# An attention kernel with products made ahead at the ends of units: the products in pieces and in another place, and half of a transposition made there too

## The chip, the core and the metric

The kernel runs on one core of one Trainium2 chip. The metric is the device time of one execution, in microseconds (us); lower is better. The time of a kernel is the median of several executions, and the profiled execution is one more with a time of its own.

A core has engines with a queue each, which run side by side and wait for one another on semaphores: TensorE (PE, matrix products; PEld are its weight loads), ScalarE (ACT), VectorE (DVE), GpSimd (POOL) and SyncE (SP, which issues most DMAs). Products land in PSUM, here held as four tiles of 128 x 1024 f32, `slot[0]` to `slot[3]`.

## What is computed

The input x is 4 batches of 2048 tokens with 256 features. Cut to what matters:

```python
xn = layernorm(x)                       # no gain, no offset
# first half of the features: attention on xn itself
x1 = layernorm(xh + mha(xh, wq1, ...), g1, be1)          # xh = xn[:, :, :128]
# the same half, smoothed along the tokens (Holt: a level and a trend)
nl = alpha * xt + (1 - alpha) * (level + trend)
nt = beta * (nl - level) + (1 - beta) * trend
x2 = layernorm(xsh + mha(xsh, wq2, ...), g2, be2)        # xsh = smoothed half
y  = concatenate([x1, x2])
attn = layernorm(y + relu(y @ w_ff1.T + b_ff1) @ w_ff2.T + b_ff2, g_ff, be_ff)
ffn  = relu(xn @ W1 + b1) @ W2 + b2                      # the second network, on xn
out  = x + attn + ffn
```

`mha` is attention with 8 heads of 16 features over all 2048 tokens.

## The kernel before

The five engines have a program each, written out in the order in which its queue runs it. There are four batches. A batch is a **prologue** (normalised x transposed, projected to queries, keys and values, for both branches), **attention**, and the **nets** (the first network and the result). Batch b + 1's prologue stands between batch b's attention and batch b's nets.

**Attention** (PE L1651 to L1763) runs 16 units per batch: 2 branches x 4 chunks of 512 queries x 2 groups of 4 heads. A unit has 16 key tiles (`kt`), and a key tile has two score products (`scores`, L1661, 8 matmuls of 32 columns of the array each, into `slot[0]` and `slot[1]` in turn), two exponentials on ScalarE (L818, 128 x 1024 each, one for each score product), and one product with the values (`values`, L1679, into `slot[2]`). The scores run three exponentials ahead (`AHEAD` = 3). A score product waits until the exponential two before its own has read its slot (`exp_done`), so no more than two wait in PSUM. In this text e0, e1, ... are the exponentials of the unit that comes next, and S0, S1, ... their score products: S0 stands in key tile 14 of the old unit, S1 and S2 around the values of key tile 15, and in the first key tile of the new unit S3 and S4 stand ahead of its first values. Those wait until VectorE has read the old unit's sums out of `slot[2]` (`evict`, L936, semaphore `o_read`).

`slot[3]`, called `side`, holds in turn all other products of attention: the second network in 8 halves, one for two units. The even unit makes the hidden layer in four parts (`hidden_part`, L1449 and L1446, the first at key tile 1), the odd unit the second layer (`second_out_part`, L1475 and L1472, key tiles 1 to 12). VectorE reads these (`hidden_pair` L987, `second_tile` L1011).

Between them, at the ends of odd units and in all batches but the last, `side` also holds **products made ahead for the next batch**, whose x is normalised in units 3, 5, 7 and 9:

- after units 3, 5, 7, 9 (`STATE_UNITS`): the state of the smoothing at the end of one chunk. `local_state_ahead` (L1697) is 4 matmuls of 128 rows x 38 columns, `next_state_ahead` (L1701) one of 2 x 2. VectorE copies the result (`states_ahead`, L1251 and L1253).
- after units 11, 13 (`SMOOTH_UNITS`): the smoothed values of one chunk. `smooth_ahead` (L1706) is 4 matmuls of 128 x 128, `carried_ahead` (L1710) one of 38 x 128 with 512 columns. VectorE copies them (`smoothed_ahead`, L1258).

`late_pieces` starts the first of them at key tile 14 (`AHEAD_KT`), behind S0; `early_piece` ends them in key tile 15, between S1 and the values. The first hidden part of the next unit waits in `hidden_free` for VectorE's copies (`ahead_saved`, with the counts of `AHEAD_SAVED`).

In the **prologue** of batches 1 to 3 the other half of the features is transposed by `turned((2, 3))` on PE: two slots of 8 transpositions each (L1499). ScalarE rounds each slot to f16 (`turned_rest`, L737), and VectorE takes the remainder (`split_turned_rest`, L1121), before it goes on to split the keys and queries of the second branch (L1137), whose parts SP then writes to DRAM (L517).

## Time and profile before

| what | value |
|---|---|
| median of 3 runs | 2489.43 us (2487.16 to 2490.48) |
| the profiled execution, its own time | 2484.1 us |
| its span on the core | 2482.5 us |
| busy: PE, ACT, DVE, POOL | 94%, 88%, 61%, 15% of the span |
| chain that ended last, by engine | ACT 64%, PE 19%, issue 8%, DVE 4%, DMA 2% |
| L818 ACT, the exponentials | 2048 of them, 1990.4 us busy |
| L1661 PE, the scores | 831.6 us busy |
| L1679 PE, the values | 1076.1 us busy |

The profile is one execution. "Busy" of PE counts every stretch in which a product is in the array, so that short products which overlap count once. A row of the timeline has the start in us from the start of the span, how long the group took, the engine, the line, what is written and read, the count, and in brackets how long the engine sat idle before it and for whom. PE records each f32 matmul twice, so that `x8` of L1697 is 4 matmuls. The chain is followed back from the last instruction, and says on which engine the time went. In the view by window a row has the stretch and its length, then busy time and count of PE, PEld, DVE, ACT and POOL, the granted clock of PE as a share of full speed, and DMA.

### The profile page before, as it was taken

The page shows a single profiled execution, that of the slowest core. Times are in us where ns is not written, and L with a number is a line of the kernel's source. Part 1 is how long each engine was busy: PE and PEld are TensorE (multiplying, and loading weights), DVE is VectorE, ACT ScalarE, POOL GpSimd, SP SyncE. Part 2 cuts the span into 40 slices and gives each one's busy share as a digit, 9 for nine tenths or more (in the row PEclk, how much of TensorE's full clock was granted, in tenths as well). Part 3 has the DMA queues.
Part 4 walks back from the last instruction along what each step waited for, and adds up shares of the span by engine and source line. Part 5 has one row for each costly group of instructions (what it writes and reads, how often), then busy time and mean ns, then how long its engine had stood idle before and what let it go on. Part 6 is the DMA issues. An engine that isn't in the chain of part 4 may idle for free.

```text
span 2482.5 us, 118006 instructions
## 1 busy us (share of the span) xinstructions
PE 2325.3 (94%) x54599; PEld 1080.0 (44%) x54599; DVE 1516.6 (61%) x3340; ACT 2177.7 (88%) x2424; POOL 382.2 (15%) x375
## 2 busy tenths in 40 slices
PE   6899999998999999999999999999999999999997
PEld 4333343345634343334663334333465333333355
DVE  6355555568755555556774555555677555556567
ACT  5899999995499999999559999999856999999953
POOL 1200110003510010000441002000054000200143
PEclk9999999999999999999999999999999999999998
DMA  8100110006110021000611003000161000300001
GB/s 227 56 21 21 46 42 16 8 8 131 52 46 21 21 55 21 12 8 7 131 52 46 20 21 64 12 12 8 41 114 53 12 12 16 60 12 12 8 14 61
DMA packets 49876, 99.22 MB, mean 40 GB/s; under 512 B 7888, under 2 KB 32464, under 8 KB 48992
## 3 DMA queue, kind: packets, MB, share of 16 engines
q1 hardware_dynamic: 42880, 76.92, 11.4%
q0 software_dynamic: 6496, 14.69, 3.4%
q8 instruction: 428, 7.01, 1.2%
q14 instruction: 72, 0.59, 0.1%
HBM read 57.45 MB, written 34.08 MB: 37 GB/s over the span
## 4 chain that ended last, share of the span: by engine, by line
ACT 64%; PE 19%; issue 8%; DVE 4%; DMA 2%; POOL 1%; SPq 0%; DVEq 0%; ACTq 0%; POOLq 0%
ACT p_sb L818 42%; ACT area L818 21%; PE slot L1813 5%; PE slot L1793 5%; PE slot L1679 4%; PE slot L1661 2%; POOL p_sb L673 1%; DVE p_sb L1137 1%; DMA m_dram<-negmax_t 1%; ACT area L833 1%; ACT p_sb L834 1%; DMA part_dram<-p_sb 1%; PE slot L1773 1%; PE slot L1697 0%; DVE rden L953 0%
## 5 line engine op out<-in xcount | busy, mean ns | idle before, releaser
L818 ACT ACTIVATE p_sb<-slot 128x1024 f32<-128x1024 f32 x1360 | 1305.2, 1076 | 17.0 <-PE slot L1661 16.5
L1661 PE MATMUL slot<-q_st,k_st 50*32 50x512 f16 x16384 | 831.6, 381 | 89.8 <-ACT p_sb L818 48.1
L818 ACT ACTIVATE area<-slot 128x1024 f32<-128x1024 f32 x688 | 685.2, 1074 | 36.8 <-PE slot L1661 36.4
L1679 PE MATMUL slot<-p_sb,v_sb 64*32 64x512 f32 x10880 | 713.9, 590 | 0.0
L1661 PEld LDWEIGHTS slot<-q_st,k_st 50*32 50x32 f16 x16384 | 232.0, 89 | 891.7 <-ACT p_sb L818 571.8
L1679 PE MATMUL slot<-area,v_sb 64*32 64x512 f32 x5504 | 362.2, 591 | 2.3 <-ACT area L818 2.3
L1011 DVE SCALAR_TENSOR_TENSOR second<-slot,second 128x256 f32<-128x256 f32 x64 | 27.0, 421 | 407.5 <-PE slot L1472 407.5
L987 DVE TENSOR_REDUCE hid_one<-slot 128x256 f32<-128x512 f32 x256 | 164.8, 685 | 131.1 <-PE slot L1446 126.0
L1679 PEld LDWEIGHTS slot<-p_sb,v_sb 64*32 64x32 f32 x10880 | 189.7, 106 | 47.5 <-issue 6.3
L1813 PE MATMUL slot<-wf_parts,p_sb 128*128 128x256 f16 x1536 | 178.6, 274 | 11.0 <-POOL p_sb L673 11.0
L936 DVE TENSOR_REDUCE o_sb<-slot 128x512 f32<-128x1024 f32 x64 | 78.4, 1225 | 175.5 <-PE slot L1679 175.5
L1793 PE MATMUL slot<-area,wf_parts 128*128 128x512 f16 x768 | 171.3, 383 | 2.7 <-DVE area L1037 2.4
L673 POOL TENSOR_TENSOR p_sb<-area,p_sb 128x512 f16<-128x512 f32 x128 | 150.3, 1176 | 106.8 <-ACT p_sb L834 101.8
L1813 PEld LDWEIGHTS slot<-wf_parts,p_sb 128*128 128x128 f16 x1536 | 148.8, 98 | 39.8 <-POOL p_sb L673 17.7
L653 POOL TENSOR_TENSOR resid<-resid,con 128x1024 f32<-128x1024 f32 x16 | 37.9, 2368 | 817.9 <-DVEq L1027 817.9
L1449 PE MATMUL slot<-xt_parts,w_parts 64*32 64x512 f16 x4096 | 159.7, 376 | 0.2 <-DVE hid_one L987 0.2
L1475 PE MATMUL slot<-w_parts,hid_parts 64*32 64x512 f16 x4096 | 159.0, 375 | 0.0
L496 POOL DMA_DIRECT2D k_st<-part_dram x48 | 24.2, 509 | 807.9 <-PE slot L1679 807.1
L833 ACT ACTIVATE area<-slot,bf_grown 128x512 f32<-128x512 f32 x128 | 87.9, 687 | 59.4 <-PE slot L1793 45.8
L1446 PE MATMUL slot<-xt_parts,w_parts 64*32 64x256 f16 x4096 | 127.9, 269 | 0.0
L953 DVE RECIPROCAL rden<-den 128x256 f32<-128x256 f32 x64 | 112.2, 1753 | 5.6 <-DVE hid_parts L999 0.5
L1793 PEld LDWEIGHTS slot<-area,wf_parts 128*128 128x128 f16 x768 | 74.0, 99 | 93.8 <-ACT p_sb L834 3.9
(148 smaller groups left out, 2341.0 us busy)
## 6 DMA issues: line engine op xcount, KB each, us to landing
part_dram<-p_sb SPq DMA_DIRECT2D x16, 1024.0 KB, 4.1
xn<-x SPq DMA_DIRECT2D x16, 512.0 KB, 4.2
second<-x SPq DMA_DIRECT2D x32, 256.0 KB, 3.2
ffn_dram<-second SPq DMA_DIRECT2D x32, 256.0 KB, 2.1
area<-ffn_dram SPq DMA_DIRECT2D x16, 512.0 KB, 5.0
out<-area SPq DMA_DIRECT2D x15, 512.0 KB, 3.2
k_st<-part_dram SPq DMA_DIRECT2D x24, 256.0 KB, 12.6
k_st<-part_dram POOLq DMA_DIRECT2D x48, 128.0 KB, 3.7
```

The costliest lines, as they stand in the source:

```text
L673: pool.tensor_tensor(h_lo[:, m, :], h_one[:, m % 2, :], h_hi[:, m, :], ALU.subtract).then_inc(hid_ready, 1)
L818: act.activation(ring[n % RING], slot[n % 2][:, :], ACT.Exp, scale=0.25 / GROW ** 2).then_inc(exp_done, 1)
L833: act.activation(h_one[:, m % 2, :], bank, ACT.Relu, bias=bf_grown[:, m:m + 1])
L953: step(dve.reciprocal(rden[:, cols], den[:, cols]))
L987: dve.tensor_reduce(hid_one[:, z, :], both, AX.X, ALU.add).then_inc(hid2_read, 1)
L1446: mm = pe.matmul(out_[:, 0:HALF_TOK], w1_lo[rows_of(r), f, at:at + ROW], xt_hi[rows_of(r), f, tok], start=False, stop=(phase == 1), skip_g ...
L1449: mm = pe.matmul(out_, w1_hi[rows_of(r), f, at:at + ROW], xt_parts[rows_of(r), :, f, tok], start=(f == 0 and phase == 0), stop=(phase == 1 ...
L1475: mm = pe.matmul(out_, hid_hi[rows_of(r), m, at:at + ROW], w2_parts[rows_of(r), :, m, :], start=(m == 0 and phase == 0), stop=(phase == 1) ...
L1661: mm = pe.matmul(slot[n % 2][ROW * j:ROW * (j + 1), r * CHUNK:(r + 1) * CHUNK], k_st[rows_, pair, at:at + ROW], q_st[rows_, pair, c_ * CHU ...
L1679: mm = pe.matmul(o_banks[ROW * j:ROW * (j + 1), r * CHUNK:(r + 1) * CHUNK], v_flat[rows_of(r), a, kt, at:at + ROW], ring[n % RING][rows_of ...
L1793: mm = pe.matmul(slot[m // 2 % 2][:, (m % 2) * CHUNK:(m % 2 + 1) * CHUNK], w[:, k, m * P:(m + 1) * P], src[:, k * CHUNK:(k + 1) * CHUNK], ...
L1813: mm = pe.matmul(bank[:, t * D:(t + 1) * D], src[:, m, t * P:(t + 1) * P], w[:, m, :], start=(m == 0 and r == 0), stop=(m == HB - 1 and r ...
```

## The change

- The products made ahead for units 3, 5, 7 and 9 (states) are no longer at key tiles 14 and 15. They stand as one block behind the first values of the next unit: `between_units` makes the 4 matmuls, `ahead_ends` the last.
- The smoothed values (after units 11 and 13) are made in columns of 128: one matmul of each kind at key tile 14, one of each at key tile 15, and two of each in the block behind the next unit's first values. The matmul of 512 columns is now four of 128.
- New: at key tiles 14 and 15 of units 5 and 7 (`TURN_UNITS`) PE transposes a chunk of the other half of the next batch's features into the upper half of `side`, 2 transpositions at each (`turn_ahead`). VectorE rounds the chunk and takes the remainder (`turned_ahead`). With both chunks, the first of the two slots in the prologue is no longer needed: there `turned((3,))` makes 8 transpositions instead of 16, ScalarE rounds one slot, and VectorE splits one.
- VectorE copies what was made ahead after `evict` instead of before it: after units 3, 9, 11 and 13 behind `second_sums`, and after 5 and 7 between `evict` and `second_sums`.

The diff, cut to its core:

```diff
-STATE_UNITS, SMOOTH_UNITS, AHEAD_KT = [3, 5, 7, 9], [11, 13], 14
-AHEAD_SAVED = {3: 2, 5: 4, 7: 6, 9: 7, 11: 8, 13: 9}
+STATE_UNITS, SMOOTH_UNITS, TURN_UNITS, AHEAD_KT = [3, 5, 7, 9], [11, 13], [5, 7], 14
+AHEAD_SAVED = {3: 2, 5: 5, 7: 8, 9: 9, 11: 10, 13: 11}
+AHEAD_MADE = {3: 1, 5: 3, 7: 5, 9: 6, 11: 7, 13: 8}
...
+                def turned_ahead(b, k):
+                    tok = slice(k * CHUNK, (k + 1) * CHUNK)
+                    dve.wait_ge(ahead_made, AHEAD_MADE[SMOOTH_UNITS[-1]] * b + AHEAD_MADE[TURN_UNITS[k]] - 1)
+                    step(dve.tensor_scalar(xt_hi[:, 1, tok], side[:, CHUNK:2 * CHUNK], X_GROW, None, ALU.mult))
+                    step.settle()
+                    dve.scalar_tensor_tensor(xt_lo[:, 1, tok], side[:, CHUNK:2 * CHUNK], X_GROW, xt_hi[:, 1, tok], ALU.mult, ALU.subtract)\
+                        .then_inc(ahead_saved, 1)
...
                         if n % 2 == 0:
+                            if next_norm and n - 1 in TURN_UNITS:
+                                turned_ahead(b, TURN_UNITS.index(n - 1))
+                                states_ahead(b, STATE_UNITS.index(n - 1))
                             if n > 0:
                                 second_sums()
+                            if next_norm and n - 1 in STATE_UNITS and n - 1 not in TURN_UNITS:
+                                states_ahead(b, STATE_UNITS.index(n - 1))
+                            if next_norm and n - 1 in SMOOTH_UNITS:
+                                smoothed_ahead(b, SMOOTH_UNITS.index(n - 1))
+                            if n > 0:
                                 invert(0)
...
-                        turned((2, 3))
+                        turned((3,))
...
-                        if unit in AHEAD_SAVED and b < B - 1 and kt == AHEAD_KT + 1:
-                            ahead_ends(unit)
...
+                    def turn_ahead(k, part):
+                        pe.wait_ge(normed, CHUNKS * (b + 1) + k + 1)
+                        for t in (2 * part, 2 * part + 1):
+                            mm = pe.transpose(side[:, CHUNK + t * P:CHUNK + (t + 1) * P], xn[:, CT * k + t, DH:D], ident)
+                        if part:
+                            mm.then_inc(ahead_made, 1)
...
+                    def between_units(unit):
                         if unit in STATE_UNITS:
+                            side_read(unit)
                             local_state_ahead(STATE_UNITS.index(unit))
                         else:
-                            smooth_ahead(SMOOTH_UNITS.index(unit))
+                            k = SMOOTH_UNITS.index(unit)
+                            smooth_ahead(k, 2)
+                            smooth_ahead(k, 3)
+                            carried_ahead(k, 2)
...
-                        if unit in AHEAD_SAVED and b < B - 1 and kt == AHEAD_KT:
-                            ahead_products(unit)
+                        if unit in TURN_UNITS + SMOOTH_UNITS and b < B - 1 and kt >= AHEAD_KT:
+                            ahead_products(unit, kt - AHEAD_KT)
+                        if unit - 1 in AHEAD_SAVED and b < B - 1 and kt == 0:
+                            ahead_ends(unit - 1)
...
                             if kt == 0:
                                 values(unit, kt)
+                                if unit - 1 in AHEAD_SAVED and b < B - 1:
+                                    between_units(unit - 1)
```

How the order of the instructions changes is shown at three places. In the rows, L1661 and L1679 of before are L1674 and L1692 of after.

PE at the end of unit 5, before. The first row shown is S0; L1697 and L1701 are the state's products.

```order
L1661 MATMUL slot<-q_st,k_st 32x512 x8
L1697 MATMUL slot<-xn,con 38x128 x4
L1661 MATMUL slot<-q_st,k_st 32x512 x8
L1701 MATMUL slot<-state,con 2x128
L1679 MATMUL slot<-p_sb,v_sb 32x512 x8
L1661 MATMUL slot<-q_st,k_st 32x512 x24
L1679 MATMUL slot<-area,v_sb 32x512 x8
L1661 MATMUL slot<-q_st,k_st 32x512 x8
```

The same place after. L1729 are the new transpositions, L1711 and L1715 the state's products.

```order
L1674 MATMUL slot<-q_st,k_st 32x512 x8
L1729 MATMUL slot<-con,xn 128x128 x2
L1674 MATMUL slot<-q_st,k_st 32x512 x8
L1692 MATMUL slot<-p_sb,v_sb 32x512 x8
L1674 MATMUL slot<-q_st,k_st 32x512 x8
L1729 MATMUL slot<-con,xn 128x128 x2
L1674 MATMUL slot<-q_st,k_st 32x512 x16
L1692 MATMUL slot<-area,v_sb 32x512 x8
L1711 MATMUL slot<-xn,con 38x128 x4
L1715 MATMUL slot<-state,con 2x128
L1674 MATMUL slot<-q_st,k_st 32x512 x8
```

The state's products have moved from both sides of S1 to behind the unit's first values and ahead of S5 (the row after L1715), and the transpositions stand behind S0 and S2.

PE at the end of unit 11, before. The first row is S0, L1706 makes the smoothed values and L1710 adds what is carried into the chunk.

```order
L1661 MATMUL slot<-q_st,k_st 32x512 x8
L1706 MATMUL slot<-con,xn 128x128 x4
L1661 MATMUL slot<-q_st,k_st 32x512 x8
L1710 MATMUL slot<-con,state 128x512
L1679 MATMUL slot<-p_sb,v_sb 32x512 x8
L1661 MATMUL slot<-q_st,k_st 32x512 x24
L1679 MATMUL slot<-area,v_sb 32x512 x8
```

The same place after, from S0 on; L1719 and L1723 are the two kinds of product.

```order
L1674 MATMUL slot<-q_st,k_st 32x512 x8
L1719 MATMUL slot<-con,xn 128x128
L1723 MATMUL slot<-con,state 128x128
L1674 MATMUL slot<-q_st,k_st 32x512 x8
L1692 MATMUL slot<-p_sb,v_sb 32x512 x8
L1674 MATMUL slot<-q_st,k_st 32x512 x8
L1719 MATMUL slot<-con,xn 128x128
L1723 MATMUL slot<-con,state 128x128
L1674 MATMUL slot<-q_st,k_st 32x512 x16
L1692 MATMUL slot<-area,v_sb 32x512 x8
L1719 MATMUL slot<-con,xn 128x128 x2
L1723 MATMUL slot<-con,state 128x128 x2
```

One matmul of each kind stands behind S0 and behind S2, and two of each behind the first values and ahead of S5.

VectorE at the end of unit 5, before: L1016 is the last step on the odd unit's network, L1251 and L1253 the copies of the state, L936 `evict`, L946 to L948 `second_sums`.

```order
L1016 TENSOR_TENSOR second<-second,con 128x256
L1251 COPY state<-slot 6x128
L1253 COPY state<-slot 2x128
L936 TENSOR_REDUCE o_sb<-slot 128x512
L946 STREAM_SHUFFLE rden<-o_sb 128x512
L948 SCALAR_TENSOR_TENSOR den<-rden,con,den 128x512
L953 RECIPROCAL rden<-den 128x256
```

The same place after: L1259 and L1261 are `turned_ahead`, L1252 and L1254 the copies, L937 `evict`.

```order
L937 TENSOR_REDUCE o_sb<-slot 128x512
L1259 TENSOR_SCALAR xt_parts<-slot 128x512
L1261 SCALAR_TENSOR_TENSOR xt_parts<-slot,xt_parts 128x512
L1252 COPY state<-slot 6x128
L1254 COPY state<-slot 2x128
L947 STREAM_SHUFFLE rden<-o_sb 128x512
L949 SCALAR_TENSOR_TENSOR den<-rden,con,den 128x512
L954 RECIPROCAL rden<-den 128x256
```

`evict` now comes first, then the transposed chunk, then the copies of the state, and `second_sums` stands behind them all.

## Rows read from the trace of the kernel before

**Rows 1.** Busy time by window: attention of batch 1 and of batch 3.

```profile
677.00:1163.00 486.00, 463.88 (x12842) 193.00 (x12841) 272.77 (x672) 474.45 (x513) 40.71 (x50) 1.00 0.10 26
1893.00:2370.00 477.00, 453.84 (x12772) 184.57 (x12769) 273.68 (x588) 472.12 (x512) 41.68 (x50) 1.00 0.09 22
```

**Rows 2.** Timeline, batch 0, end of unit 3, PE and ACT.

```profile
189.35 0.40 PE L1661 MATMUL slot<-q_st,k_st 50*32 50x512 f16 x8
...
189.68 1.07 PE L1697 MATMUL slot<-xn,con 128*38 128x128 f32 x8
189.82 1.14 ACT L818 ACTIVATE p_sb<-slot 128x1024 f32<-128x1024 f32 x1
...
190.68 0.41 PE L1661 MATMUL slot<-q_st,k_st 50*32 50x512 f16 x8
...
191.02 0.38 PE L1701 MATMUL slot<-state,con 2*2 2x128 f32 x2
...
191.32 1.09 PE L1679 MATMUL slot<-area,v_sb 64*32 64x512 f32 x16
...
192.68 1.94 ACT L818 ACTIVATE p_sb<-slot 128x1024 f32<-128x1024 f32 x2 [0.49 <-PE slot L1661]
...
196.39 3.89 ACT L818 ACTIVATE p_sb<-slot 128x1024 f32<-128x1024 f32 x4
```

**Rows 3.** Timeline, batch 0, end of unit 11, PE and ACT.

```profile
430.04 1.16 PE L1706 MATMUL slot<-con,xn 128*128 128x128 f32 x8
430.18 1.14 ACT L818 ACTIVATE area<-slot 128x1024 f32<-128x1024 f32 x1
...
431.13 0.41 PE L1661 MATMUL slot<-q_st,k_st 50*32 50x512 f16 x8
...
433.87 3.77 ACT L818 ACTIVATE p_sb<-slot 128x1024 f32<-128x1024 f32 x4 [1.24 <-PE slot L1661]
```

**Rows 4.** Timeline, batch 3 (nothing made ahead), end of unit 3, PE and ACT.

```profile
2015.19 0.40 PE L1661 MATMUL slot<-q_st,k_st 50*32 50x512 f16 x8
...
2015.67 3.88 ACT L818 ACTIVATE p_sb<-slot 128x1024 f32<-128x1024 f32 x4
...
2015.94 0.41 PE L1661 MATMUL slot<-q_st,k_st 50*32 50x512 f16 x8 [0.35 <-ACT area L818]
...
2018.69 0.41 PE L1661 MATMUL slot<-q_st,k_st 50*32 50x512 f16 x8 [0.51 <-ACT p_sb L818]
...
2018.91 1.04 PE L1679 MATMUL slot<-p_sb,v_sb 64*32 64x512 f32 x16
2019.32 2.06 ACT L818 ACTIVATE area<-slot 128x1024 f32<-128x1024 f32 x2
...
2019.78 0.40 PE L1661 MATMUL slot<-q_st,k_st 50*32 50x512 f16 x8
...
2021.33 1.02 ACT L818 ACTIVATE p_sb<-slot 128x1024 f32<-128x1024 f32 x1
```

**Rows 5.** Timeline, PE, end of batch 0's attention and the prologue's first transpositions.

```profile
552.06 1.09 PE L1679 MATMUL slot<-area,v_sb 64*32 64x512 f32 x16 [0.56 <-ACT area L818]
...
553.08 1.97 PE L1499 MATMUL slot<-con,xn 128*128 128x128 f32 x16
```

**Rows 6.** Groups by line and form, VectorE: the copies of what was made ahead.

```profile
L1258 DVE COPY area<-slot 128x512 f32<-128x512 f32 x6 | 4.2, 692 | 17.9 <-PE slot L1710 17.9
L1251 DVE COPY state<-slot 6x128 f32<-6x128 f32 x12 | 3.4, 283 | 25.9 <-PE slot L1701 25.9
```

**Rows 7.** Timeline, prologue of batch 1: the second half's splits, and SP's issue.

```profile
576.13 2.35 DVE L1121 SCALAR_TENSOR_TENSOR xt_parts<-slot,xt_parts 128x1024 f16<-128x1024 f32 x2
...
576.74 1.11 ACT L757 ACTIVATE p_sb<-slot,con 128x1024 f16<-128x1024 f32 x1 [0.70 <-PE slot L1562]
...
578.39 1.27 DVE L1137 SCALAR_TENSOR_TENSOR p_sb<-slot,con,p_sb 128x1024 f16<-128x1024 f32 x1
...
585.65 0.92 SPq L517 DMA_DIRECT2D part_dram<-p_sb  x2
```

More of the change, by code:

```diff
@@ L733, in turned_rest @@
                     def turned_rest():
-                        for i in range(2):
+                        for i in range(2) if before is None else (1,):
                             use = order.turn[2 + i]
@@ L1116, in split_turned_rest @@
                     def split_turned_rest():
-                        for i in range(2):
+                        for i in range(2) if before is None else (1,):
                             use = order.turn[2 + i]
@@ L1494, in free, with transpose8 @@
                         pe.wait_ge(work_read, w0 + j + 1)
-                    def transpose8(j, src):
+                    def transpose8(j, uses, src):
                         free(j)
@@ L1504, in turned @@
                             pe.wait_ge(normed, CHUNKS * b + 2 * (j % 2) + 2)
-                            transpose8(order.turn[j], lambda t: xn[:, 8 * (j % 2) + t, (j // 2) * DH:(j // 2 + 1) * DH])
+                            transpose8(order.turn[j], 2 if before is not None and j == 3 else 1, lambda t: xn[:, 8 * (j % 2) + t, (j // 2) * DH:(j // 2 + 1) * DH])
                     states = slot[0 if b else order.state % 4]
@@ L1637, in prologue @@
                     for i in range(2):
-                        transpose8(order.back + i, lambda t: xt[1][:, (8 * i + t) * P:(8 * i + t + 1) * P])
+                        transpose8(order.back + i, 1, lambda t: xt[1][:, (8 * i + t) * P:(8 * i + t + 1) * P])
                     maxima(1)
@@ L1702, in next_state_ahead @@
                             .then_inc(ahead_made, 1)
-                    def smooth_ahead(k):
-                        for t in range(CT):
-                            pe.matmul(side[:, t * P:(t + 1) * P], xn[:, CT * k + t, 0:DH], holt[:, 0:P],
-                                      start=(t == 0), stop=False, skip_group_check=True)
-                    def carried_ahead(k):
-                        pe.matmul(side[:, 0:CHUNK], state[:, k, :], holt_carry, start=False, stop=True, skip_group_check=True)\
-                            .then_inc(ahead_made, 1)
@@ L1713, in ahead_products, with smooth_ahead, carried_ahead @@
-                    def ahead_products(unit):
-                        pe.wait_ge(net2_read, HT * (HALVES * b + unit // 2 + 1))
+                    def smooth_ahead(k, t):
+                        pe.matmul(side[:, t * P:(t + 1) * P], xn[:, CT * k + t, 0:DH], holt[:, 0:P],
+                                  start=(t == 0), stop=False, skip_group_check=True)
+                    def carried_ahead(k, t):
+                        return pe.matmul(side[:, t * P:(t + 1) * P], state[:, k, :], holt_carry[:, t * P:(t + 1) * P],
+                                         start=False, stop=True, skip_group_check=True)
@@ new lines, in turn_ahead, with ahead_products @@
+                    def turn_ahead(k, part):
[4 more added lines that the diff above has]
+                            mm.then_inc(ahead_made, 1)
+                    def ahead_products(unit, part):
+                        if part == 0:
+                            side_read(unit)
+                        if unit in TURN_UNITS:
+                            turn_ahead(TURN_UNITS.index(unit), part)
+                        else:
+                            k = SMOOTH_UNITS.index(unit)
+                            smooth_ahead(k, part)
+                            carried_ahead(k, part)
```

20 lines of the change are left out of this document (10 added, 10 removed).

## The prediction

> **What bounds the kernel now.** I read the chain first: 64% of the span is ScalarE, nearly all of it the exponentials of L818, so attention runs at ScalarE's pace. Then the view by window [rows 1], to see whether that pace is kept: in batch 1's attention ScalarE is busy for 474.45 of 486 us, in batch 3's, where nothing is made ahead, for 472.12 of 477. So about 11.6 against 4.9 us of it are idle, and the granted clock is 1.00 and 0.99, no part of the difference. Then the timeline at the ends of odd units, which shows where.
>
> In the quiet end [rows 4] four exponentials take from 2015.67 to 2019.32, 0.91 us each. A score product reaches its exponential 0.48 us after its start (2015.19 to 2015.67). S5 starts at 2019.78, and e5 is due 0.91 behind 2019.32, at 2020.23, so S5 has no time to spare. S1 has a little: 2015.94 and 0.48 make 2016.42, and e1 is due at 2016.58, so 0.16. S2, like S0, has none, since e0 started exactly 0.48 behind S0. The reader is to see that PE is almost as full as ScalarE: a product of more than some 0.5 us between two scores stops the exponentials.
>
> **What the products made ahead cost now.** After unit 3 of batch 0 [rows 2] from e0 to e6 are 6.57 us (189.82 to 196.39); in the quiet end [rows 4] they are 5.66 (2015.67 to 2021.33). The end costs 0.91. At e2 the loss was 1.03 (2.86 less two steps of 0.915); 0.12 comes back, because the quiet end itself loses 0.18 at e6, which a late ScalarE doesn't. After unit 11 [rows 3] e0 to e2 take 3.69, a loss of 1.86, with the same return 1.74. In three batches with four ends of the first kind and two of the second this is 3 x (4 x 0.91 + 2 x 1.74) = 21.4 us. Rows 1 say the same: 6.7 us more of idle per batch. That is the most the change can win in attention.
>
> **Part 1, the block behind the first values.** It stands between S4 and S5, together with the values, and S5 has nothing to spare. PE runs its products in order, so what the block lasts, S5 is late. The idle time of PE at this place, 0.51 us ahead of S4 [rows 4], lies in front of the values and can't be used by a block behind them. Way in: the values go over to scores in 0.87 (2018.91 to 2019.78, [rows 4]) and to whole-array products in 1.02 (552.06 to 553.08, [rows 5]), so 0.15. Four matmuls of L1697 up to the next scores: 1.00; L1701 up to the next product: 0.30 [rows 2]. Both contain a way out, which now is needed once; I take one off at the size of the way in, 0.15. That makes 0.15 + 1.00 + 0.30 - 0.15 = 1.30 us, between 1.0 (both ways free) and 1.45. S6 and the rest follow as in the quiet end. So each of the four state ends costs 1.30 instead of 0.91: +0.39. The two products stood apart before, and each found some slack ahead of its scores; as one block they find none.
>
> **Part 2, the smoothed values.** The block is 0.15 + 1.09 (430.04 to 431.13, [rows 3]) = 1.24: four matmuls of 128 columns again. Ahead of it come two pieces. A piece is half of those four: (1.09 - 0.15) / 2 + 0.15 = 0.62, and it starts 0.33 behind its scores (189.35 to 189.68 in rows 2), so S1 comes 0.95 behind S0. In the quiet end it is 0.75 [rows 4]. It is 0.20 late, e1 takes 0.16 of that, but the values and S2 behind it are 0.20 late with none to spare. The second piece, behind S2, makes S3 0.20 late, of which e3 feels 0.04; S4 waits for its slot anyway. Together 1.24 + 0.20 + 0.01 = 1.45 instead of 1.74: -0.29 for each of two ends. The gain is that the 512-column matmul no longer stands ahead of S2.
>
> **Part 3, the transpositions in units 5 and 7.** Two of them behind S0 and two behind S2. Sixteen take 1.97 [rows 5], at most 0.12 each, so 0.33 + 0.24 + 0.15 = 0.72 from S0 to S1, under the quiet 0.75: nothing. If they cost what a piece of part 2 does, it is 0.20 in each of 6 ends.
>
> Here the trace is to be held against a rule. A product of another shape than the 64 x 32 tiles starts 0.33 behind its scores [rows 2], values start 0.22 behind theirs [rows 4]; with the 0.15 above, a visit to the whole array pays 0.11 to 0.15 to get in, and as much out. The Trainium skill, TensorEngine Tiling (Array Packing), Key Properties, says that a change of tiling mode drains the engine; by that rule, the trace agrees. It speaks against this change: the visits go from 12 in a batch to 14 (units 3 and 9 have one instead of two, the other four have three), by that count alone some 2 x 0.26 x 3 = 1.6 us more.
>
> VectorE: `turned_ahead` is two steps of 128 x 512. The nearest row has 0.69 [rows 6], so 1.5 us with the gap, done about when the state's products are. The first hidden part waits for the copies. In the time of rows 4, S5 starts at 2019.78 + 1.30 = 2021.08, S6 1.09 later, and the hidden part at 2022.4. The state's two copies of 0.28 each [rows 6] start about when S5 does and end near 2021.9, 0.5 us ahead; the smoothed copy of 0.69 ends some 0.4 ahead. I cost both at nothing. If this cover goes, everything of PE waits, the next scores included.
>
> **Part 4, the prologue.** PE makes 8 transpositions instead of 16, but the second slot's start waits for VectorE as before, and the projections behind it for the maxima: nothing. VectorE has one L1121 instead of two: 2.35 / 2 = 1.18 us less [rows 7]. L1137 behind it could start at 577.2, but needs ScalarE's L757, done at 576.74 + 1.11 = 577.85. So it starts at 577.9 instead of 578.39: 0.5 us. SP's store of these parts (585.65) follows VectorE, and the nets wait for that store. So 0.5 us, three times: -1.5. Bounds: 0 (SP or PE decides) and 1.2 each.
>
> **The sum.** 3 x (4 x 0.39 - 2 x 0.29) = +2.9 in attention, -1.5 in the prologues: +1.4 us. Against the profiled execution's 2484.1 this is 2485.5; the median of the runs shown is 2489.43, 5.3 above it, and the forecast stands on that: 2490.8. Its own range: with the block at 1.0, 18 x 0.3 = 5.4 less, 2485.4; with the block at 1.45, turned pieces at 0.20 and nothing in the prologue 2.7 + 1.2 + 1.5 more, 2496.2.
>
> **Rivals.** A change under 0.2%, 5 us, is about what can't be told from none.
> (a) Part of the block is hidden after all: PE's idle 0.51 us at the boundary does count, as when `evict` lets the values go earlier or the scores' slack is larger than I read it. Then a state end costs 0.79 and a smoothed one 0.94: 3 x (-4 x 0.12 - 2 x 0.80) = -6.2, with the prologue -7.7: 2481.7. For it: 0.51 us is really idle. Against: it lies before the values. 14%.
> (b) The whole block is hidden and all 21.4 go: 2466.5. Against it speaks that S5 has no slack. 5%.
> (c) Slower: the way from the values' tiles into the whole array and back costs more than the one row of rows 5 shows, since those transpositions load other weights than the 38- and 128-column products do. It decides from 0.2 us per end more than in my sum (18 ends, 3.6 us); at 0.3 it is +5.4: 2496.2. For it: two more visits per batch, and no slack where they stand. Against: rows 2 and 3 price the ways within 0.04 of each other. 17%.
> (d) The prologue gains nothing, because what VectorE saves is not what the store waits for: 2492.3. 15%.
>
> **How the numbers follow.** The forecast has 49%. Faster by over 0.2%: (a), (b) and the forecast's edge, 20%. Slower: (c) and the edge of (d), 20%. Within 0.2%: 60%. The range leaves out (b) and the far end of (c): 2481 to 2497.
>
> **What would show it.** Right: at the ends of units 3 to 9 no stall at e1 and e2, and one of about 1.3 us at e5; after units 11 and 13 about 0.2 at e2 and 1.2 at e5; L1137's first step of the prologue 0.5 us earlier against L1154. Wrong: a stall at e5 under 0.9 ((a), (b)) or over 1.5 (c); the first hidden part (L1449 of before) waiting for VectorE; a stall at e2 after units 5 and 7. ScalarE's idle time in attention of batch 1 should stay within 1 or 2 us of today's 11.6.

## Result and profile after

| | before | after |
|---|---|---|
| median of the runs | 2488.30 us (10 runs, 2485.60 to 2490.48) | 2496.05 us (10 runs, 2491.05 to 2501.19) |
| ratio | 1 | 1.0031, 95% interval 1.0021 to 1.0042 |
| profiled execution | 2484.10 us | 2491.05 us |

The change makes the kernel slower, by 7.7 us between medians and 6.9 between the profiled executions. The forecast was 1.4 more, 2490.8 us. The time is 5 above that and inside the range of 2481 to 2497. But at 0.31% it is beyond the 0.2% within which the prediction put it with 60%; for slower than that it had 20%.

The end of unit 3 in batch 0 of the kernel after, timeline of ScalarE and then of TensorE (start, busy time, engine, line, operation, in brackets the idle time before). They answer to [rows 2] and [rows 4]; L819, L1674, L1692, L1711 and L1715 were L818, L1661, L1679, L1697 and L1701. In the first view e0 to e3 are the row at 189.95, e4 starts at 193.60 and e5 at 195.95; in the second the block of L1711 and L1715 stands ahead of S5 at 195.47.

```profile
189.95 3.89 ACT L819 ACTIVATE p_sb<-slot 128x1024 f32<-128x1024 f32 x4
193.60 1.15 ACT L819 ACTIVATE area<-slot 128x1024 f32<-128x1024 f32 x1
195.95 1.02 ACT L819 ACTIVATE area<-slot 128x1024 f32<-128x1024 f32 x1 [1.20 <-PE slot L1674]
197.03 1.94 ACT L819 ACTIVATE p_sb<-slot 128x1024 f32<-128x1024 f32 x2
```

```profile
192.97 0.41 PE L1674 MATMUL slot<-q_st,k_st 50*32 50x512 f16 x8 [0.51 <-ACT p_sb L819]
193.20 1.04 PE L1692 MATMUL slot<-p_sb,v_sb 64*32 64x512 f32 x16
194.17 1.06 PE L1711 MATMUL slot<-xn,con 128*38 128x128 f32 x8
195.17 0.38 PE L1715 MATMUL slot<-state,con 2*2 2x128 f32 x2
195.47 0.41 PE L1674 MATMUL slot<-q_st,k_st 50*32 50x512 f16 x8
```

No stall at e1 and e2 any more, one at e5. From e0 (189.95) to e6 (197.03) are 7.08 us, 1.42 over the quiet 5.66; before it was 0.91. The block starts 0.97 behind the values, where the next scores follow after 0.87: 0.10 of way in. From its start to S5 are 1.30 us, 1.00 for the four matmuls of L1711 and 0.30 for the one of L1715. Together 1.40, and S5 is that late.

After unit 5, with the transposed chunk, ScalarE's timeline reads:

```profile
250.41 2.06 ACT L819 ACTIVATE area<-slot 128x1024 f32<-128x1024 f32 x2
252.24 2.97 ACT L819 ACTIVATE p_sb<-slot 128x1024 f32<-128x1024 f32 x3
256.42 1.02 ACT L819 ACTIVATE p_sb<-slot 128x1024 f32<-128x1024 f32 x1 [1.20 <-PE slot L1674]
```

e0 to e4 follow one another without a stall, and e5 waits for the block. From S0 to S1, with two transpositions between them, are 0.75 us (249.94 to 250.69), as in the quiet end.

The end of unit 11, the same two views, answering to [rows 3] (L1719 and L1723 were L1706 and L1710):

```profile
432.63 2.20 ACT L819 ACTIVATE area<-slot 128x1024 f32<-128x1024 f32 x2
434.88 1.02 ACT L819 ACTIVATE p_sb<-slot 128x1024 f32<-128x1024 f32 x1
436.05 1.94 ACT L819 ACTIVATE p_sb<-slot 128x1024 f32<-128x1024 f32 x2 [0.15 <-PE slot L1674]
438.91 1.02 ACT L819 ACTIVATE p_sb<-slot 128x1024 f32<-128x1024 f32 x1 [0.93 <-PE slot L1674]
439.99 1.02 ACT L819 ACTIVATE area<-slot 128x1024 f32<-128x1024 f32 x1
```

```profile
432.16 0.40 PE L1674 MATMUL slot<-q_st,k_st 50*32 50x512 f16 x8
432.49 0.49 PE L1719 MATMUL slot<-con,xn 128*128 128x128 f32 x2
432.90 0.48 PE L1723 MATMUL slot<-con,state 38*128 38x128 f32 x2
433.32 0.41 PE L1674 MATMUL slot<-q_st,k_st 50*32 50x512 f16 x8
...
437.15 0.71 PE L1719 MATMUL slot<-con,xn 128*128 128x128 f32 x4
437.79 0.71 PE L1723 MATMUL slot<-con,state 38*128 38x128 f32 x4
438.43 0.41 PE L1674 MATMUL slot<-q_st,k_st 50*32 50x512 f16 x8
```

e0 to e6 are 7.36, 1.70 over the quiet end; before 1.74. A piece of two products puts S1 1.16 behind S0 (432.16 to 433.32), not 0.95: each of its two products, which differ in shape, takes 0.41 to 0.42. The block, 437.15 to 438.43, lasts 1.28.

The window of batch 1's attention, against [rows 1] (columns: window, its length, busy time and instructions of PE, PEld, DVE, ACT, POOL, then the granted clock, DMA share, GB/s), with two short windows of the prologue ahead of batch 2:

```profile
678.00:1164.00 486.00, 465.94 (x12848) 192.24 (x12854) 273.72 (x675) 474.24 (x512) 40.74 (x50) 1.00 0.09 26
```

```profile
1182.00:1185.00 3.00, 1.07 (x16) 0.90 (x16) 2.71 (x4) 0.73 (x1) 0.00 (x0) 1.00 0.64 257
1185.70:1188.70 3.00, 3.00 (x13) 1.83 (x12) 2.36 (x3) 1.02 (x1) 0.00 (x0) 0.51 0.84 335
```

11.8 us of ScalarE are idle in attention, as before 11.6: at this grain the view doesn't show a difference of 2 us, since the edges of the window lie elsewhere (it holds 512 instructions of ScalarE here, 513 before). The last row shows what nobody had looked for. Three microseconds of the prologue ran at a granted clock of 0.51, the lower of TensorE's two levels (1.2 GHz). TensorE's timeline there, and the same place one batch earlier, where the clock stayed up:

```profile
1182.78 1.07 PE L1597 MATMUL slot<-k_diag,p_sb 128*128 128x128 f16 x16 [1.27 <-ACT p_sb L758]
1185.48 1.71 PE L1512 MATMUL slot<-con,xn 128*128 128x128 f32 x8 [1.64 <-DVEq L1141]
1186.98 1.91 PE L1571 MATMUL slot<-hid_parts,con 128*128 128x512 f16 x4
1188.69 0.83 PE L1575 MATMUL slot<-hid_parts,con 128*128 128x512 f16 x2
```

```profile
576.24 1.07 PE L1512 MATMUL slot<-con,xn 128*128 128x128 f32 x8 [1.63 <-DVEq L1141]
577.51 1.02 PE L1571 MATMUL slot<-hid_parts,con 128*128 128x512 f16 x4 [0.21 <-DVE negmax L1155]
578.38 0.59 PE L1575 MATMUL slot<-hid_parts,con 128*128 128x512 f16 x2
```

In the kernel before the same place reads:

```profile
571.21 1.07 PE L1584 MATMUL slot<-k_diag,p_sb 128*128 128x128 f16 x16 [1.27 <-ACT p_sb L757]
572.48 1.06 PE L1499 MATMUL slot<-con,xn 128*128 128x128 f32 x8 [0.21 <-DVEq L1140]
573.91 1.06 PE L1499 MATMUL slot<-con,xn 128*128 128x128 f32 x8 [0.37 <-DVEq L1140]
```

Before, TensorE lay idle for 0.21 and 0.37 us. With one half of the transpositions gone it lies idle for 1.6 in one piece, and then the matmuls may come slower (1186.98 to 1188.69 is 1.71 for what takes 0.87 at 577.51).

The prologue of batch 1, VectorE, answering to [rows 7], and ahead of it the row of before from which the lead is counted; L1155 was L1154:

```profile
573.86 2.36 DVE L1154 TENSOR_REDUCE negmax<-slot 128x64 f32<-128x1024 f32 x2
```

```profile
576.19 2.36 DVE L1155 TENSOR_REDUCE negmax<-slot 128x64 f32<-128x1024 f32 x2
578.54 1.22 DVE L1122 SCALAR_TENSOR_TENSOR xt_parts<-slot,xt_parts 128x1024 f16<-128x1024 f32 x1
580.21 2.72 DVE L1138 SCALAR_TENSOR_TENSOR p_sb<-slot,con,p_sb 128x1024 f16<-128x1024 f32 x2 [0.45 <-ACT p_sb L758]
```

L1138 starts 4.02 behind L1155, before 4.53 (573.86 to 578.39): 0.51 earlier. From the last exponential of one attention to the first of the next are 126.92 us here, 127.40 before. But ahead of batches 2 and 3 of this execution, where the clock fell, they are 128.18 and 128.23.

### The profile page after: what moved, and what is told of

Its sections match the earlier page's. It is cut to its first block, busy times and chain, and to the rows that moved or that the text cites. A ratio compares the mean times of both kernels' runs of the same rounds, so it can differ in the third digit from the quotient of the medians.

```text
span 2489.4 us, 118099 instructions
## 1 busy us (share of the span) xinstructions
PE 2333.8 (94%) x54635; PEld 1082.2 (43%) x54635; DVE 1520.8 (61%) x3349; ACT 2175.6 (87%) x2421; POOL 382.7 (15%) x375
## 4 chain that ended last, share of the span: by engine, by line
ACT 65%; PE 18%; issue 8%; DVE 5%; DMA 3%; POOL 2%; SPq 0%; DVEq 0%; ACTq 0%; POOLq 0%
ACT p_sb L819 42%; ACT area L819 21%; PE slot L1850 5%; PE slot L1830 4%; PE slot L1692 3%; PE slot L1674 2%; POOL p_sb L674 2%; DVE p_sb L1138 1%; DMA part_dram<-p_sb 1%; DMA m_dram<-negmax_t 1%; ACT p_sb L835 1%; ACT area L834 1%; PE slot L1711 0%; PE slot L1810 0%; DVE rden L954 0%
## 5 line engine op out<-in xcount | busy, mean ns | idle before, releaser
L819 ACT ACTIVATE p_sb<-slot 128x1024 f32<-128x1024 f32 x1360 | 1307.4, 1080 | 21.1 <-PE slot L1674 19.9
L1674 PE MATMUL slot<-q_st,k_st 50*32 50x512 f16 x16384 | 837.6, 381 | 84.3 <-ACT p_sb L819 43.8
L819 ACT ACTIVATE area<-slot 128x1024 f32<-128x1024 f32 x688 | 687.1, 1078 | 38.6 <-PE slot L1674 37.6
L1692 PE MATMUL slot<-p_sb,v_sb 64*32 64x512 f32 x10880 | 714.3, 589 | 0.1
L1674 PEld LDWEIGHTS slot<-q_st,k_st 50*32 50x32 f16 x16384 | 231.6, 89 | 880.0 <-ACT p_sb L819 558.2
L1692 PE MATMUL slot<-area,v_sb 64*32 64x512 f32 x5504 | 362.1, 590 | 2.5 <-ACT area L819 2.3
L1692 PEld LDWEIGHTS slot<-p_sb,v_sb 64*32 64x32 f32 x10880 | 191.9, 106 | 41.1 <-issue 1.0
L937 DVE TENSOR_REDUCE o_sb<-slot 128x512 f32<-128x1024 f32 x64 | 78.4, 1225 | 209.7 <-PE slot L1692 209.7
```

Of the source, the lines that this page charges most:

```text
L819: act.activation(ring[n % RING], slot[n % 2][:, :], ACT.Exp, scale=0.25 / GROW ** 2).then_inc(exp_done, 1)
L1674: mm = pe.matmul(slot[n % 2][ROW * j:ROW * (j + 1), r * CHUNK:(r + 1) * CHUNK], k_st[rows_, pair, at:at + ROW], q_st[rows_, pair, c_ * CHU ...
L1692: mm = pe.matmul(o_banks[ROW * j:ROW * (j + 1), r * CHUNK:(r + 1) * CHUNK], v_flat[rows_of(r), a, kt, at:at + ROW], ring[n % RING][rows_of ...
```

## The experiments

S0 to S6 are the scores and e0 to e6 the exponentials around a unit's end. Lengths "over the quiet end" are e0 to e6 less 5.66, all 12 state ends or all 6 smoothed ones within 0.02 of the number given. Ratios are to the kernel before. Diffs are against the changed kernel unless another is named.

**Which part costs: the states' block alone.** The smoothed values as in the kernel before, no transposed chunks, VectorE's copies as in the change.

```diff
-STATE_UNITS, SMOOTH_UNITS, TURN_UNITS, AHEAD_KT = [3, 5, 7, 9], [11, 13], [5, 7], 14
+STATE_UNITS, SMOOTH_UNITS, TURN_UNITS, AHEAD_KT = [3, 5, 7, 9], [11, 13], [], 14
...
-                        if unit - 1 in AHEAD_SAVED and b < B - 1 and kt == 0:
+                        if unit - 1 in STATE_UNITS and b < B - 1 and kt == 0:
                             ahead_ends(unit - 1)
...
```

> Only the states' products are moved (one block behind the next unit's first values, VectorE's copies behind evict); no transposed chunks, smoothed values as before. Theory P (the place and the changes of mode inside the block): each of 12 state ends costs 1.42 us instead of 0.91 by the two traces, so 12 x 0.51 = 6.1 us more than before, ratio 1.0025, with a stall of about 1.4 at e5 and none at e1 and e2. Rival Q (the loss comes with the transposed chunks and VectorE's two new steps): within 2 us of before, ratio 1.000 to 1.001.

Measured: 2495.03 us, ratio 1.0022 (1.0013 to 1.0032); state ends 1.42 over the quiet one. The block at its new place is the loss: 12 x 0.51 = 6.1 us more than before, 5.5 by the ratio. Chunks and pieces are not needed for it.

**Without the transposed chunks.**

```diff
-STATE_UNITS, SMOOTH_UNITS, TURN_UNITS, AHEAD_KT = [3, 5, 7, 9], [11, 13], [5, 7], 14
+STATE_UNITS, SMOOTH_UNITS, TURN_UNITS, AHEAD_KT = [3, 5, 7, 9], [11, 13], [], 14
...
-                        for i in range(2) if before is None else (1,):
+                        for i in range(2):
...
-                        turned((3,))
+                        turned((2, 3))
```

> The changed kernel without the transposed chunks (the prologue again makes both slots). P: 6.1 more in the state ends and 6 x 0.04 less in the smoothed ones, so 5.8 us above before, ratio 1.0024, and 1 to 1.5 us above what the changed kernel's attention and prologues would give, which shows what the chunks are worth. Q: back at before, ratio 1.000.

Measured: 2496.50 us, ratio 1.0029 (1.0017 to 1.0041). The 1.5 us that the chunks should bring (0.0006) don't show: the changed kernel with them is at 1.0031, 0.0002 the other way. The intervals alone would still allow them.

**The smoothed values alone in pieces.**

```diff
...
-                        if unit - 1 in AHEAD_SAVED and b < B - 1 and kt == 0:
+                        if unit - 1 in SMOOTH_UNITS and b < B - 1 and kt == 0:
                             ahead_ends(unit - 1)
```

(The states' products stand at key tiles 14 and 15 again, and there are no transposed chunks.)

> Only the smoothed values are made in pieces as in the changed kernel; states as before, no transposed chunks. P: an end with pieces costs 1.70 instead of 1.74, so 6 x 0.04 = 0.3 us less than before, ratio 0.9999, with stalls of about 0.26, 0.16, 0.26 and 1.03 at e1, e2, e3 and e5. The sum in the prediction had 1.45 per end, 1.7 us less. Q: no difference either.

Measured: 2491.01 us, ratio 1.0003 (0.9994 to 1.0012); smoothed ends 1.70. The pieces give back what the block takes, and no more.

**The same block one place earlier.** Between S3 and S4, where TensorE waits for a slot anyway, instead of behind the values.

```diff
...
                                 values(unit, kt)
+                            elif unit - 1 in AHEAD_SAVED and b < B - 1:
+                                between_units(unit - 1)
+                                ahead_ends(unit - 1)
...
-                                if unit - 1 in AHEAD_SAVED and b < B - 1:
-                                    between_units(unit - 1)
```

> The changed kernel, with the block moved across one score product and the first values: it stands between S3 and S4 instead of behind the first values. P: between S3 and S4 PE has 0.70 us with nothing to do, so of the block (about 1.4 and 1.4 us) only 0.7 delays S4 and what follows: a state end costs 0.7 instead of 1.42, a smoothed one about 1.35 instead of 1.70; 12 x 0.7 + 6 x 0.35 = 10.5 us less than the changed kernel, 2 to 4 us less than before, ratio 0.998 to 0.999. Rival R (the block costs what it lasts, wherever it stands, as the chip loses the time to the changes of mode): as the changed kernel, ratio 1.003.

Measured: 2488.29 us, ratio 0.9993 (0.9984 to 1.0002), 9 us under the changed kernel by the ratios; state ends 0.73, as expected, smoothed ends 1.54, where 1.35 was expected. TensorE's timeline at the end of unit 3, batch 0, behind the row of S3 in the quiet end of the kernel before:

```profile
2017.77 0.41 PE L1661 MATMUL slot<-q_st,k_st 50*32 50x512 f16 x8 [0.34 <-ACT p_sb L818]
```

```profile
191.32 0.41 PE L1674 MATMUL slot<-q_st,k_st 50*32 50x512 f16 x8 [0.34 <-ACT p_sb L819]
191.66 1.07 PE L1711 MATMUL slot<-xn,con 128*38 128x128 f32 x8
192.66 0.38 PE L1715 MATMUL slot<-state,con 2*2 2x128 f32 x2
192.96 0.41 PE L1674 MATMUL slot<-q_st,k_st 50*32 50x512 f16 x8
```

The block is as long as in the changed kernel. In the quiet end S4 comes 0.92 us behind S3 (2017.77 to 2018.69), here 1.64 (191.32 to 192.96): it is 0.72 late, and the other half of the block lies in time in which TensorE had nothing to do. So the slack in front of the values is real and that behind them nil. The smoothed ends gain only 0.16, since there the second piece makes S3 late, and that already took some of the slack.

**What a change of shape inside the block costs.** The last product gets the shape of the four ahead of it; the next state is not computed.

```diff
...
-                        pe.matmul(side[0:2, 0:P], carry_state, state[0:2, k, :], start=False, stop=True, skip_group_check=True)\
+                        pe.matmul(side[0:HOLT_ROWS, 0:P], holt_local[:, 0, :], xn[:, CT * k, 0:DH], start=False, stop=True, skip_group_check=True)\
```

> As the changed kernel, but the last product of each states' block (2 x 2 by 128) is replaced by a fifth one of the shape of the four ahead of it (38 rows of output, 128 columns), so that the block has no change of shape inside; the next state is not computed. Theory P (a change of shape inside the whole array costs about 0.15 as well): the block takes 0.11 + 5 x 0.213 + 0.15 = 1.3 us and the state end is 1.3 to 1.35 over the quiet one instead of 1.42. Theory Q (only the ways between the 64 x 32 tiles and the whole array cost, the rest of the excess is matmul time): five equal matmuls take as long as before, 1.41 to 1.45, and the state end stays at 1.42 or more.

Measured: one execution, state ends 1.33 instead of 1.42. TensorE's timeline, end of unit 3:

```profile
193.20 1.06 PE L1711 MATMUL slot<-xn,con 128*38 128x128 f32 x8
194.10 0.38 PE L1715 MATMUL slot<-xn,con 128*38 128x128 f32 x2
194.41 0.41 PE L1674 MATMUL slot<-q_st,k_st 50*32 50x512 f16 x8
```

Four matmuls up to the fifth take 0.90 now, 1.00 with the change of shape behind them: going from a product on 128 rows and 38 columns of the array to one on 2 and 2 costs 0.10 us. The fifth takes 0.30 to 0.31 up to the scores whatever its shape. The trace says how many rows and columns a product uses, not in which mode the array runs it, so whether this is a change of mode too isn't shown.

**Spread over the slack.** From the version with the block between S3 and S4, without chunks: one product behind S0, one behind S2, the rest between S3 and S4, the carried smoothed values as one 512-column product.

```diff
-                        if unit in TURN_UNITS + SMOOTH_UNITS and b < B - 1 and kt >= AHEAD_KT:
+                        if unit in AHEAD_SAVED and b < B - 1 and kt >= AHEAD_KT:
                             ahead_products(unit, kt - AHEAD_KT)
...
-                        if unit in TURN_UNITS:
-                            turn_ahead(TURN_UNITS.index(unit), part)
+                        if unit in STATE_UNITS:
+                            local_state_ahead(STATE_UNITS.index(unit), (part,))
                         else:
...
+                            smooth_ahead(SMOOTH_UNITS.index(unit), part)
```

> The products laid where PE was read to have room, and none behind the first values. State ends: the first local product behind S0, the second behind S2, the last two and the next state's product between S3 and S4. Smoothed ends: the first two products behind S0 and S2, the other two and one carried product of 512 columns between S3 and S4; no transposed chunks. Theory P (a visit costs its matmuls, 0.21 each, about 0.11 to get in and 0.15 at each later change of shape, and only what exceeds the idle time of PE at its place is lost): one local product behind S0 is 0.47 with both ways, about the piece of rows 7's kind that fits; between S3 and S4 the state's three last about 0.84 against 0.70 idle, so some 0.15 lost, and the state end is 0.2 to 0.4 over the quiet one, where before it was 0.91. The smoothed block lasts 0.11 + 0.43 + 0.15 + 0.85 = 1.5, so 0.8 lost, 0.8 to 1.1 over the quiet end, before 1.74. In sum 3 x (4 x 0.6 + 2 x 0.8) = 12 us less than before, 2475 to 2481. Theory Q (the time goes with the number of visits: three per end instead of two): 18 more visits at 0.26 cost 4.7 us, and the kernel is no faster than the version with the block between S3 and S4, 2488 or more.

Measured: 2478.49 us, ratio 0.9963 (0.9950 to 0.9977), faster than both kernels; state ends 0.29, smoothed ends 1.12. TensorE at the end of unit 3:

```profile
188.49 0.40 PE L1674 MATMUL slot<-q_st,k_st 50*32 50x512 f16 x8
188.81 0.41 PE L1711 MATMUL slot<-xn,con 128*38 128x128 f32 x2
189.23 0.41 PE L1674 MATMUL slot<-q_st,k_st 50*32 50x512 f16 x8
...
191.40 0.63 PE L1711 MATMUL slot<-xn,con 128*38 128x128 f32 x4
191.96 0.38 PE L1715 MATMUL slot<-state,con 2*2 2x128 f32 x2
192.27 0.41 PE L1674 MATMUL slot<-q_st,k_st 50*32 50x512 f16 x8
```

S1 comes 0.74 behind S0, as in the quiet end. By ends this is 3 x (4 x 0.62 + 2 x 0.62) = 11.2 us less than before; the ratio says 9.2. Three visits per end cost less here than two in the kernel before or one in the changed kernel, since most of their time fits their places.

**The chunks again.** Four kernels. First the block between S3 and S4 without chunks (diff as in the second experiment):

> The version with the block between S3 and S4, and without the transposed chunks. It tells what these chunks bring by themselves. Theory P (they cost nothing in attention and bring 0.5 us in each prologue): state ends stay at 0.73 over the quiet one, smoothed ends at 1.54, the undisturbed stretch between two attentions is 127.4 instead of 126.9, and the kernel takes 1.5 us more than the version with them, whose ratio was 0.9993: 0.9999. Theory Q (the chunks cost somewhere else what they bring, or more, since the changed kernel with them was not faster than without): ratio 0.9985 to 0.9993.

Measured: 2484.39 us, ratio 0.9984 (0.9974 to 0.9993). With the chunks it was 0.9993, so it is faster without them, not slower. Then the spread version with chunks (in units 5 and 7 they take the places behind S0 and S2):

```diff
...
+                            local_state_ahead(STATE_UNITS.index(unit), range(CT) if unit in TURN_UNITS else (2, 3))
```

> The spread version with the transposed chunks put back in units 5 and 7; there the transpositions take the places behind S0 and S2, so the five products of the state stand together between S3 and S4. Theory P (the room is used once: what fits behind S0 and S2 for nothing can be the chunks or the state's products, not both): the ends of units 5 and 7 are 0.73 over the quiet one instead of 0.29, 6 x 0.44 = 2.6 us, the prologues give back 1.5, so it is 1.1 us above the spread version, 2478 to 2481 and ratio 0.9968. Theory Q (the chunks are worth more than that, or the state's products behind S0 and S2 cost something that the exponentials of that end don't show): it is faster than the spread version, ratio under 0.9958.

Measured: 2482.16 us, ratio 0.9975 (0.9965 to 0.9985), 3 us above the spread version where 1.1 was expected. In three pairs the chunks came worse than reckoned, by 2.0, 3.7 and 1.9 us; in each pair the intervals overlap, but all three go the same way. The next two, both with the block between S3 and S4, split them: chunks made but not used (the prologue whole), and the prologue halved without making them, so that half of the other features stays as the batch before left it and the output is not the reference's. The first, cut; the second has no chunks and `turned((3,))`:

```diff
-                        for i in range(2) if before is None else (1,):
+                        for i in range(2):
...
-                        turned((3,))
+                        turned((2, 3))
```

> The version with the block between S3 and S4; the transposed chunks are made in units 5 and 7, but the prologue makes all of them again as in the kernel before, so only what they cost in attention is left. Theory P (nothing in attention, 1.5 us gained in the prologues): as without chunks, ratio 0.9984. Theory Q (they cost 2 to 3 us in attention, since with them the kernels took 0.5, 2.2 and 1.9 us more than without them, where 1.5 less was expected): ratio 0.9992 to 0.9998, above the 0.9984 of the version without chunks.

> The version with the block between S3 and S4; no transposed chunks are made in attention, and the later prologues still make only half of these transpositions (the other half is left as the batch before had it, so the output is not the reference's). Only what the prologue gains is left. Theory P: 0.5 us in each of three prologues, ratio 0.9978, undisturbed stretch between two attentions 126.9. Theory Q (what the prologue saves is given back behind it): ratio 0.9984 as with the whole prologue.

Measured: made and unused 2485.78 us, 0.9988 (0.9979 to 0.9997), as without chunks within the intervals, with the same ends of 0.73 and 1.54; halved prologue alone 2488.61 us, 0.9997 (0.9988 to 1.0006), slower than both theories had it. So the chunks cost attention nothing that shows, and the halved prologue, meant as the gain, looks like the loss (0.9997 against 0.9984, intervals that just overlap). That led to its timeline, shown above. Over all kernels profiled up to here, the matmuls at this place ran at half clock in 11 of 15 later prologues with halved transpositions, and in 1 of 21 with whole ones. That one (the kernel before, ahead of batch 3) stood behind an idle stretch of 1.59 us one group of products earlier; in the same place of the run with the smoothed values in pieces the clock stayed up behind 1.59 us.

**TensorE kept busy.** It makes all 16 transpositions again; nobody reads the first eight, and ScalarE and VectorE still do half. Once on the spread version with chunks, once on the changed kernel.

```diff
-                            transpose8(order.turn[j], 2 if before is not None and j == 3 else 1, lambda t: xn[:, 8 * (j % 2) + t, (j // 2) * DH:(j // 2 + 1) * DH])
+                            transpose8(order.turn[j], 1, lambda t: xn[:, 8 * (j % 2) + t, (j // 2) * DH:(j // 2 + 1) * DH])
...
-                        turned((3,))
+                        turned((2, 3))
```

> The spread version with transposed chunks, but TensorE alone makes all 16 transpositions of the later prologues again; nobody reads the first eight, ScalarE and VectorE still do half. Background: in the profiles with the halved prologue the matmuls behind its eight transpositions ran at half the granted clock in 11 of 15 later prologues, each 0.7 to 1.3 us later for it; with all 16, in 1 of 21. Theory P (TensorE lies idle for 1.6 us in the place of the first eight, and the clock falls for that): the clock stays up, at least two of the three prologues run undisturbed there, the gain of 0.5 us each is kept, and the kernel is 1 to 3 us faster than without them: ratio 0.9963 to 0.9971. Theory Q (the falls have to do with something else of that prologue): half clock there as often as before, ratio 0.9975.

> The changed kernel itself with the same edit: TensorE makes all 16 transpositions, the others half. Theory P: no half clock behind these transpositions, 1 to 3 us less than the changed kernel, ratio 1.0019 to 1.0027; what then remains over the kernel before are the attention's 5.8 us less 1.5. Theory Q: as the changed kernel, 1.0031.

Measured: on the spread version 2481.05 us, 0.9971 (0.9959 to 0.9984), against 0.9975 too little to tell; all three stretches between attentions 126.9. On the changed kernel 2492.09 us, 1.0013 (1.0004 to 1.0022), by the ratios 4.5 us less than the changed kernel's 1.0031, where 1 to 3 were expected. No half clock there in any of the six prologues. The changed kernel with the eight unread transpositions, the same place as above, TensorE's timeline and window:

```profile
1184.92 1.06 PE L1512 MATMUL slot<-con,xn 128*128 128x128 f32 x8 [0.20 <-DVEq L1141]
1186.35 1.06 PE L1512 MATMUL slot<-con,xn 128*128 128x128 f32 x8 [0.37 <-DVEq L1141]
1187.63 1.02 PE L1571 MATMUL slot<-hid_parts,con 128*128 128x512 f16 x4 [0.21 <-DVE negmax L1155]
```

```profile
1185.70:1188.70 3.00, 2.42 (x16) 1.42 (x15) 2.85 (x4) 1.02 (x1) 0.00 (x0) 1.00 0.83 330
```

The executions of each kernel, taken together, say the same. The granted clock over a whole execution, averaged by kernel, is 0.9909 to 0.9914 in the four kernels with the halved prologue that ran several times, 0.9922 to 0.9933 in the seven with the whole one, and 0.9932 and 0.9929 in the two with TensorE kept busy. For the changed kernel it is 0.9910, with the eight unread transpositions 0.9929. Among executions of one kernel 0.001 less clock goes with 1.4 us more (211 executions), so these 0.0019 stand for about 2.6 us, an estimate.

## Why the prediction was off

- **The bound, and where the slack lies.** Right. (One figure of it was misread: [rows 1] has a granted clock of 1.00 in both windows, not 1.00 and 0.99.) ScalarE paces attention, the block is lost in full behind the values, and the stalls moved from e1 and e2 to e5 after units 3 to 9. Put ahead of S4 the same block loses 0.73 instead of 1.42, so rival (a) does not hold for the place that the change chose: the idle time counts only for what stands in front of the values.
- **Part 1, the size of the block.** The mechanism was right and the size was off: 1.42 per end, forecast 1.30. The step that failed is "both contain a way out, which now is needed once; I take one off". The matmuls up to the next product still take 1.00 with L1715 behind them, because going from a product on 128 x 38 of the array to one on 2 x 2 costs 0.10 (0.90 without it), where the prediction took a way out of 0.15 off. Way in 0.10 + 1.00 + 0.30 = 1.40. The upper bound, 1.45, held. 12 x 0.12 = 1.4 us.
- **Part 2, the smoothed values.** The same step once more. The piece was priced as half of four equal products, 0.62, but its two products differ in shape: 0.41 + 0.42 = 0.83. S1 is 0.41 late instead of 0.20. S3 behind the second piece is too, but S4 waits for its slot anyway, as the prediction said. With the block's 1.28 that makes 1.70 instead of 1.45, and of the gain of 0.29 per end 0.04 is left. 6 x 0.25 = 1.5 us.
- **Part 3, the transpositions in attention.** Right. After unit 5 the exponentials run through (no stall at e1 and e2; those ends are 1.42 as the others), and made but unused the chunks change nothing that shows. The rule that a change of tiling mode drains the engine (the Trainium skill, TensorEngine Tiling (Array Packing), Key Properties) agrees with these rows, 0.10 on the way in. The sum by the number of visits, though, points the wrong way: the spread version has 18 visits in a batch, where the changed kernel has 14, and is the fastest.
- **VectorE's copies.** Right: after unit 5 they end at 256.64, 0.6 us ahead of the hidden part at 257.24, and TensorE's waits of the whole execution hold none of a hidden part for VectorE.
- **Part 4, the prologue.** VectorE's step came 0.51 us earlier, as forecast, and undisturbed stretches between attentions are 0.48 shorter (126.92 against 127.40). The step that failed is "PE makes 8 transpositions instead of 16 ...: nothing". Work off the critical path was taken away, TensorE then idled for 1.6 us, and the matmuls behind it, which are on the path, often ran at half clock: a stretch of 128.18 instead of 126.92, so a fall costs 1.3 us where the halving gains 0.5. That a wait between matmuls can let the clock fall and the next ones start at the lower level also stands in the Trainium skill, TensorE: Matmul & The Clock Gate, section "HAM oscillation — how this bites in real kernels". It speaks of waits for a DMA, longer than the 1.64 us here; the trace shows a fall behind this shorter one in 11 of 15 prologues and none in the other 4. Rival (d), which held that nothing is gained, named no gain but not this cause, and did not allow for a loss.
- **The sum.** 1.4 forecast, 2.9 for the changes of shape, and for the clock 4.5 by the ratios (1.0031 less 1.0013), about 2.8 by the traces (11 of 15 falls at 1.3, three prologues, an estimate) or 2.6 by the granted clocks: 6.9 to 8.8, measured 7.7. Each ratio is known to about 0.001, 2.5 us, so the 4.5 may be anything from 1 to 8. That the clock costs time is shown; how much is not settled.
- **Rival (c)** gave 2496.2, close to the time measured, with 0.3 us per end from dearer ways in and out. The ends are dearer, by 0.16 on average, but not for its reason: the way in is 0.10, less than the 0.15 reckoned, and the excess lies in the changes of shape inside block and piece. The rest of its number is the clock. So it hit by luck.

**Left open.** The clock also falls at other places, at the first products of the nets between attentions above all: in 11 of the 21 later prologues that were whole and 4 of the 15 that were halved. So in the profiled executions the stretches between attentions have the same mean, 128.3 us, with and without the halving, and its cost shows in the medians, the granted clocks and at its own place only. Where the prologue is halved the clock falls less often at the nets (4 of 15 against 11 of 21), so a part of the falls may only have moved; with TensorE kept busy it fell there once in 6. In attention TensorE sometimes stalls for 0.5 to 2 us at a clock of 1.00 with nothing released late ("issue" in its rows), 2 to 9 us per execution, other ones each time. I tried nothing on either. They are why single profiles of one kernel say little below 5 us here.

## What to carry to other kernels

Before moving a block of work, find the idle time of its engine to the side of the wait on which the block will stand: idle in front of a product is lost to work behind it, and the same block cost half as much one place earlier. Price a block by its shapes, not by its matmuls and two ways: a change of shape inside it cost 0.10 us here, as much as the way in. And work that is off the critical path may keep TensorE's clock up for work that is on it; when such work is removed, look at the granted clock just behind the gap.

## What was not expected of the hardware

- A matmul on 2 rows and 2 columns of the array behind ones on 128 and 38 costs 0.10 us more than another of their own shape (1.00 against 0.90 for the four matmuls ahead of it).
- Behind an idle stretch of 1.64 us, itself behind only 1.07 us of matmuls and 1.27 idle, the granted clock of the next 3 us was 0.51; in another batch of the same execution it was 1.00 behind the same idle time. With idle stretches of 0.2 and 0.37 instead it stayed at 1.00, in 26 of 27 prologues.
- Eight transpositions whose output nobody reads made a kernel faster (1.0031 to 1.0013 by ratio, 4.5 us with some 3.4 either way), and its mean granted clock went from 0.9910 to 0.9929.
